# Sum by source: order of scales, node additions, scans and masks on VectorE, and place of the roots on ScalarE

### What is the reference?

```python
h = jnp.maximum(_layernorm(x, axis=-1), 0.0)          # rows with mean 0, variance 1, then relu
x = x + _L2_gnn_ref(h, edge_index, nbr_w, self_w, b)

def _L2_gnn_ref(node_feats, edge_index, nbr_w, self_w, b):
    src, dst = edge_index[0], edge_index[1]
    nbr_features = node_feats[dst]
    nbr_sum = jax.ops.segment_sum(nbr_features, src, num_segments=node_feats.shape[0])
    nbr_msg = jnp.tanh(nbr_sum @ nbr_w + b)
    self_msg = node_feats @ self_w
    return self_msg + nbr_msg
```

### Which lines change?

On VectorE the scales of a pair are computed ahead of the additions of the nodes of the round before, and the backward scans ahead of the masks. On ScalarE the roots of the next pair are taken in the round before, ahead of the copy of the second edge block's sums (in the last round, which has one edge block and no next pair, the call has nothing to do); those of the first pair are taken ahead of the loop.

```diff
--- before.py
+++ after.py
@@ -2214,14 +2214,14 @@
                     v.tensor_scalar(none[:], c.srcF[:], 0.0, None, ALU.is_lt).then_inc(S("spare_off"), 1)
                     v.tensor_tensor(spareF[:], spareI[:].rearrange("p m k -> p (m k)"), c.srcF[:], ALU.subtract).then_inc(S("spare_off"), 1)
                     v.wait_ge(S("spare_off"), 2)
+                last_scales(edges(m))
+                scales(lnn, nodes(m))
                 if m:
                     with_rows(m - 2)
-                last_scales(edges(m))
-                scales(lnn, nodes(m))
+                for g, b in edges(m):
+                    to_whole_run(g, b)
                 for g, b in edges(m):
                     same_source(g, b)
-                for g, b in edges(m):
-                    to_whole_run(g, b)
                 for g, b in edges(m):
                     targets(g, b)
             with_rows(starts[-1])
@@ -2241,12 +2241,15 @@
                 act.wait_ge(S("node_turned"), n + 1)
                 lnn.apply(act, j, n, rn[j], xn[n % 8], S("rn"))
 
-            for m in starts:
-                some = nodes(m)
-                for n, j in some:
+            def roots(m):
+                for n, j in nodes(m):
                     lnn.root(act, j, n)
                 for g, b in edges(m):
                     ln.root(act, b, g)
+
+            roots(0)
+            for m in starts:
+                some = nodes(m)
                 for g, b in edges(m):
                     edge_norm(g, b)
                 for n, j in some:
@@ -2259,6 +2262,8 @@
                     act.wait_ge(S("node_turned"), n + 5)
                     act.activation(rnT[j][:], flat(psN[j]), ACT.Copy).then_inc(S("rnT"), 1)
                 for g, b in edges(m):
+                    if b or g == EM - 1:
+                        roots(m + 2)
                     act.wait_ge(S("summing"), g + 3)
                     if g > 3:
                         act.wait_ge(S("put"), (g - 3) * 64)
```

### What did one profiled run look like?

How to read it: one execution, slowest core, us unless ns; L and a number is a source line. 1 busy time by engine, 2 the same in 40 slices (tenths; PEclk the granted TensorE clock), 3 DMA queues, 4 the chain that set the end, 5 groups by cost and what they waited for, 6 DMA issues and landing times. The chain is left out here.

```text
span 6998.2 us, 99802 instructions
## 1 busy us (share of the span) xinstructions
PE 4918.3 (70%) x24601; PEld 3377.0 (48%) x24601; DVE 4501.1 (64%) x12625; ACT 2899.7 (41%) x6395; POOL 3602.1 (51%) x3498
## 2 busy tenths in 40 slices
PE   0688865685766757846644377769999978878665
PEld 0465654543435435435423376656666634444333
DVE  4455546897888778869766588856666623367443
ACT  0556654262543533635520055546666523333000
POOL 4677755573472652741555644531101167755777
PEclk9989987897988979969876577779999989999887
DMA  2356445834626528426414556646666556689544
GB/s 75 129 173 126 123 138 192 251 92 138 199 86 196 151 68 237 124 85 218 142 57 140 172 139 153 152 133 256 257 250 261 228 175 214 209 290 335 151 149 137
DMA packets 818722, 1189.53 MB, mean 170 GB/s; under 512 B 119484, under 2 KB 414796, under 8 KB 818350
## 3 DMA queue, kind: packets, MB, share of 16 engines
q1 hardware_dynamic: 424828, 715.18, 31.5%
q0 software_dynamic: 135760, 223.88, 12.9%
q10 hardware_dynamic: 257860, 247.47, 10.3%
HBM read 576.54 MB, written 617.28 MB: 171 GB/s over the span
## 5 line engine op out<-in xcount | busy, mean ns | idle before, releaser
L1374 POOL DMA_INDIRECT source_rows<-hp_table,idxE x980 | 979.9, 1000 | 456.7 <-issue 295.6
L2675 DVE TENSOR_TENSOR sage_gw<-sage_ring,invdeg 128x1024 f32<-128x1024 f32 (+1 forms) x147 | 153.8, 1046 | 600.0 <-DMA sage_ring<-r_x_table,sage_srcI 304.7
L2341 POOL COPY sagen_x_kept<-sagen_rx 128x512 f32<-128x512 f32 x98 | 95.4, 1012 | 834.3 <-DVE sagen_fin L2428 815.4
L2587 POOL DMA_INDIRECT sage_ring<-hidden_table,idxS x392 | 391.6, 999 | 197.2 <-issue 114.5
L2066 POOL DMA_INDIRECT sum_by_src<-bysrc_rows,accI x196 | 315.6, 1610 | 334.1 <-ACT bysrc_rows L2265 173.2
L2842 PE MATMUL sage_psO<-sage_agg,Wn 128*128 128x512 f32 x784 | 409.3, 626 | 0.0
L1558 POOL TENSOR_TENSOR msg_gw<-source_rows,alpha 128x512 f32 (+1 forms) x147 | 150.4, 1042 | 449.2 <-PE msg_psA L1811 321.4
L2823 PE MATMUL sage_psA<-ident,sage_gw 128*128 128x128 f32 x980 | 163.5, 315 | 272.0 <-DVE sage_gw L2675 271.5
L2749 ACT ACTIVATE sage_new<-sage_psO,bcol 128x512 f32<-128x512 f32 x147 | 101.0, 687 | 603.0 <-PE sage_psO L2842 603.0
L1810 PE MATMUL msg_psA<-ident,msg_gw 128*128 128x128 f32 x980 | 280.8, 319 | 96.7 <-DVE msg_hw L1566 92.9
L2683 DVE TENSOR_TENSOR_SCAN sage_agg<-sage_carried,sage_agg,sage_psA 128x512 f32<-128x512 uint8 x245 | 302.5, 1268 | 69.5 <-PE sage_psA L2823 65.8
(11 more groups left out here) (426 smaller groups left out, 14943.9 us busy)
## 6 DMA issues: line engine op xcount, KB each, us to landing
hp_table<-chain_hp SPq DMA_DIRECT2D x294, 256.0 KB, 2.7
msg_hd<-hp_table SPq DMA_DIRECT2D x294, 256.0 KB, 2.9
hp_table<-msg_rows ACTq DMA_DIRECT2D x245, 256.0 KB, 5.1
r_x_table<-sagen_rx SPq DMA_DIRECT2D x98, 512.0 KB, 2.6
hidden_table<-sagen_h0row SPq DMA_DIRECT2D x98, 512.0 KB, 6.3
hidden_table<-sagen_h1row SPq DMA_DIRECT2D x98, 512.0 KB, 4.3
hidden_table<-sage_rows ACTq DMA_DIRECT2D x98, 512.0 KB, 4.2
msg_extra<-x_of_dst_T SPq DMA_DIRECT2D x147, 256.0 KB, 4.3
```

The lines of the kernel that those rows point to most:

```text
L1374: pool.indirect_dma_start(out=rows[:, m * K4 + k, :], out_offset=None, in_=c.HP[l], in_offset=bass.IndirectOffsetOnAxis(ap=column(c.idxE, ...
L2587: pool.indirect_dma_start(out=ring[b][:, k, :], out_offset=None, in_=table, in_offset=bass.IndirectOffsetOnAxis(ap=column(srcI if s == 0 e ...
```

### How long did it take before?

| | |
|---|---|
| time, median of 3 runs | 6992.56 us (6991.76 to 6997.39) |
| profiled execution, its own time | 6999.95 us |
| profiled execution, span | 6998.2 us |
| granted TensorE clock, mean of the span | 0.874 |
| indirect transfers of the changed stage, first and last start | 4042.1 and 4659.1 us |
| stretch 4060 to 4640 us: TensorE, VectorE, ScalarE, GpSimd busy | 453.67, 473.28, 321.17, 291.23 us |
| granted TensorE clock in that stretch | 0.80 to 0.81 |

### What was predicted before the run?

The prediction took GpSimd's wait for landed transfers as the bound: 24 rounds x 1.8 us = 44 us at most, of which it took 38 because of longer landings. It forecast 6955 us, range 6942 to 6976.

### What happened to the run time?

New time over old: 0.9898, so faster.

| | before | after |
|---|---|---|
| time, median of 4 runs | 6992.16 us (6988.66 to 6997.39) | 6919.31 us (6912.33 to 6933.44) |
| ratio | | 0.9898 (95% interval 0.9881 to 0.9915) |
| profiled execution, its own time; span | 6999.95; 6998.2 us | 6912.33; 6910.6 us |
| first start of an indirect transfer of the stage | 4042.1 us | 4025.7 us |
| last start of one | 4659.1 us | 4575.0 us |

The kernel is 72.85 us faster by the medians. In the two profiled executions 67.7 us of the difference lie between the first and the last indirect transfer of the changed stage. The stage also began 16.4 us earlier after the change, though no code in front of it differs. That much is scatter between executions: in the eight traces of this study, all with the same code ahead of the stage, the first load of node rows is issued between 3992.6 and 4008.9 us.

A forecast was written before the change was run, and what follows sets the result against it.

The forecast's parts named there:

- the ring: One round through VectorE, ScalarE and TensorE, 25.6 us; moving node additions out lets ScalarE's norms, idle 3.68 us, start earlier.
- the roots: On ScalarE, roots and scales fit before or around the second row copy, so norms can start right behind it.
- GpSimd takes over as the limit: GpSimd's transfers wait for earlier ones to land, so only 1.8 us a round can go, to about 23.8 us.
- estimate of 22.3 us for the other engines' round: VectorE, busy about 20.9 us of a round, must now pass through ScalarE for the roots: 22.3 us estimated.
- the four row buffers stalled them: With four row buffers the engines other than GpSimd run ahead and then stall, leaving a round of about 23.8 us.
- the size of the gain: Over 24 rounds of the stage, 44 us at most, of which 38 us were taken, giving 6955 us.
- the landing time: GpSimd's wait until a block's earlier transfers have landed, 4.38 us; 4.3 us of each row-copy wait would stay.
- The waits for row copies: GpSimd's waits for one block of each pair: 137.6 us over the stretch, 6.1 us a round, 1.8 us of it removable.
- The 6 us that the prediction took off for busier queues: More transfers in flight should lengthen some landings on GpSimd's queue, so 38 us were taken of the 44 us.
- 24 x 1.8: Rounds of the stage times the GpSimd wait that can go in each, given as 44 us at most.
- The fear of a landing of 5.5 us instead of 4.3: Strongest contrary case: tighter rounds load the queues, 48 landings cost 58 us against 44 won, 7007 us; slower 0.03.

### Why was the prediction wrong, and where it was right?

**Right: the ring, and what opens it.** The prediction said that ScalarE's norms stood idle for 3.68 us because VectorE made the scales behind the node additions, and that taking the additions out would shorten the round. That is the main cause of the measured outcome: with the scales alone put ahead of the additions, the kernel took 6921.55 us, the changed one 6919.31 us, the one before about 6990 us. With the backward scans put back behind the masks, and the rest as changed, it took 6906.86 us, so the scans paid nothing. The row copies came every 25.48 us before and every 22.26 us with this one part; with all of the change it is 21.83 us.

**Right, but worth nothing by itself: the roots.** The early roots alone left the kernel at 6989.0 us, since the norms still waited 4.24 us for scales. With the scales ahead, the early roots shorten the engines' round by some 0.3 us (22.26 to 22.00), which GpSimd's slower round hides.

**Right: GpSimd takes over as the limit.** After the change it needed 22.66 us a round against 21.83 us of the other engines. With half of the blocks sent to a second table, so that landings no longer held it, the stage of the changed kernel shrank from 549.3 to 532.0 us (6907.7 us for the whole kernel); in the kernel before, the same edit changed nothing (617.0 us both times). The prediction's estimate of 22.3 us for the other engines' round was near the 21.83 us measured. It also said that they would run ahead until the four row buffers stalled them. That did not come, since no row copy of the changed kernel waited for a landing: GpSimd fell behind by only 0.83 us in each round, and the end came first.

The landings were not all that GpSimd waited for: seven of the 48 gaps between blocks were ended by `accI`, the row numbers that VectorE computes last in its round. SyncE issued loads or stores of nodes' rows among the transfers of all seven of these blocks, and these gaps (4.98 us in the mean) were no longer than the 18 others of that kind (5.04 us), so little seems to hang on it; how long those seven landings took, the trace does not show.

```profile
4309.33 0.17 DVE L2195 TENSOR_TENSOR accI<-bysrc_dup,srcF 128x4 int32<-128x4 f32 x1
4309.51 1.56 POOL L2066 DMA_INDIRECT sum_by_src<-bysrc_rows,accI  x1 [3.79 <-DVE accI L2195]
```

**Wrong: the size of the gain, by the landing time.** The prediction took 4.3 us, the wait for landed transfers that one block of each pair showed, as the least that any block must wait. It allowed 44 us at most, and took 38 of them, for 6955 us. Measured were 72.85 us. The gap from the end of a block's transfers to the start of the next block's had a mean of 3.96 us after the change, and 23 of the 48 gaps were under 3.2 us. The difference of about 35 us is made up of these terms, the first three read inside the stage:

- The landing. The 23 short gaps of the changed kernel were mostly near 2.7 us, where the shortest before was 3.41 us. 48 x (4.3 - 3.96) = 16 us.
- The waits for row copies were 6.40 us in the mean of all of them, not 6.1, because the lines view puts some of them under other names: 24 x 0.3 = 7 us. Slightly shorter issuing adds 1.8 us.
- The 6 us that the prediction took off for busier queues were not lost, since the mean of 3.96 us holds whatever the busier queues cost.
- 72.85 - 67.7 = 5 us lie outside the stage, in code that is the same. Executions differ by more than that ahead of the stage, so this part is chance.

These come to about 36 us; the prediction's own product, 24 x 1.8, is 43.2 and not 44, which makes it 35. The fear of a landing of 5.5 us instead of 4.3 came half true: about one gap in two took 5.03 us in the mean, and the others, with 2.81 us, more than made up for it.

The windows below are four gaps of the changed kernel, each from the end of a block's last issue to the start of the next block's first; the last three columns are TensorE's clock, the DMA share and GB/s. The third is the one above that ended with `accI`, so its landing took at most 3.79 us.

```profile
4282.11:4288.32 6.21, 6.21 (x37) 6.21 (x38) 5.74 (x31) 2.25 (x5) 0.00 (x0) 0.65 0.85 254
4295.48:4298.21 2.73, 2.73 (x25) 2.48 (x23) 2.31 (x5) 2.73 (x8) 0.00 (x0) 1.00 0.73 158
4305.72:4309.51 3.79, 3.79 (x31) 3.79 (x30) 3.33 (x18) 2.32 (x5) 0.00 (x1) 0.83 0.69 171
4316.66:4319.32 2.66, 2.25 (x21) 2.04 (x19) 2.66 (x16) 2.55 (x7) 0.00 (x1) 1.00 0.28 25
```

And these are SyncE's issues over the same time in the changed kernel, from its timeline:

```profile
4278.77 2.58 SPq L2096 DMA_DIRECT2D x_and_own_part_table<-bysrc_y  x4
4283.50 2.93 SPq L2120 DMA_DIRECT2D bysrc_sbc<-src_row  x2
4295.67 2.82 SPq L2088 DMA_DIRECT2D bysrc_xn<-x_table  x4
...
4301.20 2.46 SPq L2096 DMA_DIRECT2D x_and_own_part_table<-bysrc_y  x4
```

The two long gaps, 6.21 and 3.79 us, follow stores of 1 MB of nodes' rows that were issued from 4278.77 and from 4301.20 us, among the block's transfers. The two short ones have no such transfers there; in the second of the four, 1 MB of loads was issued only when all of the block's transfers were out, and it ended after 2.73 us at 158 GB/s all the same.

It is so over the whole stage. Ahead of 25 gaps of the changed kernel SyncE had issued loads or stores of nodes' rows while the block's own four transfers were being issued: 5.03 us in the mean. Ahead of the other 23 it had not: 2.81 us. With each node store made twice (6932.77 us) these were 30 gaps of 5.11 us and 18 of 2.76 us. In the kernel before it was 47 of 48 gaps, so its trace could not show the short kind, and every second landing was hidden behind a longer wait for the row copy besides. The 4.38 us that the prediction used are of a block whose last two transfers were issued at 4301.60 and 4303.47 us, with these loads of 1 MB among them:

```profile
4301.66 3.00 SPq L2088 DMA_DIRECT2D bysrc_xn<-x_table  x4
```

So the row that it took as a floor was a landing behind 1 MB of other traffic. What stands in the queues ahead of a transfer goes with its landing in these rows; that this order, and not the direction of the traffic or the addresses, is the cause was not tried. The Trainium skill, "DMA: Bandwidth & Descriptors", section "Latency and other measured facts", puts an access to HBM at 0.2 us on average and 2 us at high load, calls it the larger part of a transfer's fixed cost of about 2 us, and says that a lighter load on HBM makes that cost smaller. The trace agrees in direction, 2.66 us with 25 GB/s moved and 6.21 us with 254 GB/s, but the difference is larger than those figures give, and a gap with 158 GB/s moved took 2.73 us.

### What carries over to other kernels?

Where one engine closes a ring with work that the next stage of the ring doesn't need (here additions of finished rows ahead of tiny scales), put the small thing that others wait for first. Look then for the engine that would be the next limit, and bound its round by the shortest of its waits that the trace shows, not by a typical one. Here the shortest gap before, 3.41 us, would have bounded the gain at 256.2 - 48 x 3.41 = 92 us (256.2 us is the sum of the 48 gaps before), and the gaps fell by 66 us. A wait that hides behind a longer one may be shorter than it looks, and a landing measured among a burst of other transfers is no floor: ask which transfers will be issued beside it after the change. A step that ends early but whose result is used only behind the old wait, like the roots here, brings nothing until that wait is gone.

### What did the runs show of the hardware?

- The landing of four accumulating indirect transfers of one block (4 x 64 KB) was between 2.6 and 6.4 us in the same loop of the changed kernel, with no change to the transfers: 2.81 us in the mean of the 23 gaps where no loads or stores of nodes were issued among them, 5.03 us where some were.
- TensorE's granted clock, a mean over its two levels of 1.2 and 2.4 GHz, was 0.80 of the upper one between 4100 and 4500 us before the change and 0.88 after it; TensorE was busy for 311.92 us of the 400 before and 330.08 us after. Inside a round of the changed kernel it was at the upper level from 4290 to 4298 us (1.00), through the sums and the nodes' products. From 4276 to 4282 us TensorE was busy for 3.03 us and stood still for 0.88 us ahead of most of the nodes' transposes, waiting for norms (clock 0.81), and behind that, from 4282.8 to 4287 us, the clock was 0.56. The products of the run sums fell there and took 3.62 us for sixteen, against 2.72 us in the round of the trace before, where the clock was 0.71 from 4315 to 4318 us.
- Putting the roots ahead of the second row copy cost nothing in this round, since TensorE's sums ended (4293.77 us) just before the last root did (4293.81 us): the copy came 3.57 us after the first in one round (4290.24 and 4293.81 us), the same as before (4321.52 and 4325.09 us).
